# Second layer of a two-layer convolution kernel: four coefficient buffers, earlier window copies, and the 64-channel rest on half of TensorE's rows

**Profile.** One profiled execution on the slowest core, in us unless ns is written; L12 is line 12 of the kernel. 1 busy time (PEld: TensorE's weight loads), 2 busy tenths in 40 slices (PEclk: granted clock), 3 DMA queues, 4 the chain that ended last, 5 costly groups with the idle time before them and its releaser, 6 DMA issues. The chain is left out here.

```text
span 3855.1 us, 61708 instructions
## 1 busy us (share of the span) xinstructions
PE 3439.1 (89%) x20608; PEld 2729.5 (71%) x20608; DVE 3289.7 (85%) x3354; ACT 2851.5 (74%) x3963; POOL 2901.0 (75%) x1289
## 2 busy tenths in 40 slices
PE   0599999999998999999999499998999998999997
PEld 0587777877777777877777378887677665767764
DVE  7689999999999999999999856665788887888888
ACT  0289899999998999998999522226777776777774
POOL 1179898889999998888998655555777776777775
PEclk9999999999999999999999699999999999999998
DMA  9611212122123222212121389993232333233232
GB/s 368 260 65 64 74 66 81 64 74 81 63 86 90 74 70 76 79 65 74 64 73 54 133 294 385 376 385 144 97 147 108 136 146 114 97 135 147 108 121 102
DMA packets 207724, 504.98 MB, mean 131 GB/s; under 512 B 13396, under 2 KB 96356, under 8 KB 207076
## 3 DMA queue, kind: packets, MB, share of 16 engines
q1 hardware_dynamic: 183492, 439.13, 31.2%
q10 hardware_dynamic: 16768, 58.83, 3.8%
q0 software_dynamic: 7200, 3.54, 0.5%
HBM read 310.36 MB, written 155.71 MB: 121 GB/s over the span
## 5 line engine op out<-in xcount | busy, mean ns | idle before, releaser
L904 DVE SCALAR_TENSOR_TENSOR banks<-u,taps,banks 128x1024 f32<-128x1024 f32 x1344 | 1684.1, 1286 | 90.0 <-ACT banks L731 69.9
L855 POOL TENSOR_TENSOR pool_y<-pool_y,product 128x1024 f32<-128x1024 f32 x512 | 1225.9, 2394 | 182.1 <-ACT product L731 125.7
L611 PE MATMUL banks<-x_high,wq_high 128*128 128x512 f32 x1728 | 731.5, 423 | 32.7 <-issue 32.7
L1706 POOL TENSOR_TENSOR p_x<-p_x,f_product 128x1024 f32<-128x1024 f32 (+1 forms) x272 | 616.8, 2268 | 189.4 <-ACT f_product L1618 163.3
L731 ACT ACTIVATE product<-u,taps 128x1024 f32<-128x1024 f32 x640 | 729.4, 1165 | 8.1 <-POOL pool_y L855 8.1
L611 PE MATMUL banks<-x_high,wq_low 128*128 128x512 f32 x1728 | 688.8, 399 | 0.0
L611 PE MATMUL banks<-x_low,wq_high 128*128 128x512 f32 x1728 | 687.7, 398 | 0.0
L1759 DVE SCALAR_TENSOR_TENSOR banks<-f_u,taps,banks 128x1024 f32<-128x1024 f32 (+1 forms) x510 | 626.5, 1228 | 8.9 <-ACT banks L1618 1.2
L720 ACT ACTIVATE u<-banks,bias 128x512 f32<-128x512 f32 x576 | 403.9, 701 | 158.9 <-PE banks L611 158.7
L611 PEld LDWEIGHTS banks<-x_high,wq_high 128*128 128x128 f32 x1728 | 329.6, 191 | 92.0 <-issue 34.6
L611 PEld LDWEIGHTS banks<-x_low,wq_high 128*128 128x128 f32 x1728 | 328.7, 190 | 80.7
(11 more groups left out here) (210 smaller groups left out, 6730.3 us busy)
## 6 DMA issues: line engine op xcount, KB each, us to landing
st_x<-in_x SPq DMA_DIRECT2D x32, 1536.0 KB, 11.4
loaded<-v_scratch SPq DMA_DIRECT2D x32, 1536.0 KB, 15.0
p_x<-in_x SPq DMA_DIRECT2D x32, 1536.0 KB, 16.4
x_scratch<-p_x ACTq DMA_DIRECT2D x32, 1536.0 KB, 13.0
loaded<-x_scratch SPq DMA_DIRECT2D x32, 1536.0 KB, 9.6
p_x<-x_scratch SPq DMA_DIRECT2D x30, 1536.0 KB, 6.8
out<-p_x SPq DMA_DIRECT2D x30, 1536.0 KB, 5.6
a_x<-in_x SPq DMA_DIRECT2D x29, 1536.0 KB, 7.2
```

What stands on the lines that cost most here:

```text
L611: last = nc.tensor.matmul(up[h], w[:, k, t * P:(t + 1) * P], xp[:, s, k, h * HALF:(h + 1) * HALF], start=(k == 0 and i == 0), stop=(k == T ...
L855: nc.gpsimd.tensor_tensor(to, to, product[:, ADDED.index((e, i)) % PRODUCTS], ALU.add).then_inc(pooled, 1)
L904: nc.vector.scalar_tensor_tensor(image(to), shifted(t, tap), taps[:, t, tap:tap + 1], image(acc[d % 2]), ALU.mult, ALU.add).then_inc(done, 1)
L1706: nc.gpsimd.tensor_tensor(to, to, product[:, i % PRODUCTS, 0:height(c) * W], ALU.add).then_inc(pooled, 1)
```

**Timings so far.**

| | before |
|---|---|
| median of 3 runs | 3853.81 us |
| profiled execution | 3856.97 us |
| its span in the profile | 3855.1 us |
| TensorE matmul (PE) busy in the span | 3439.1 us (89%) |
| VectorE (DVE) | 3289.7 us (85%) |
| ScalarE (ACT) | 2851.5 us (74%) |
| GpSimd (POOL) | 2901.0 us (75%) |
| mean granted TensorE clock | 0.979 |

**Task.**

```python
def _L1_conv_ref(x, fft_filter, w_in, w_dw, w_out):   # P = 8
    t = einsum('bchw,oc->bohw', x, w_in)              # 384 -> 384 channels
    tf = rfft2(t in 8x8 blocks) * fft_filter          # filter per channel
    t = irfft2(tf)
    t = conv3x3_depthwise(t, w_dw)
    x1, x2 = t[:, :192], t[:, 192:]
    g = gelu(x1, approximate=False) * x2
    return einsum('bchw,oc->bohw', g, w_out)          # 192 -> 384 channels

x = x + _L0_conv_ref(_gn(x), ...)
x = x + _L1_conv_ref(_gn(x), ...)
```

**Patch.** Everything but the wider weight load of `wo` lies in the second layer.

- `spectra` has four buffers in place of two, and VectorE waits for the back transform of four blocks earlier.
- ScalarE issues the window copy of a block directly behind the pixels' copy, ahead of the centre taps.
- The output weights of the rest are loaded twice, into rows 0 to 63 and 64 to 127, where rows 64 to 127 were zeros. The gated rest is kept in rows 0 to 63 for the first half of the columns and in rows 64 to 127 for the second half. The rest matmuls read 64 rows each.
- ScalarE's GELU of the rest writes into `aside`, and the separate copy into `aside` is gone.
- One output step now makes both halves of one output tile (four float32 matmuls), at three blocks of a slot in place of six. The residual sums come in pairs.
- VectorE's taps, gate, filter and sums, ScalarE's products and GpSimd's additions stand at other places in the slot.

```diff
-                         (wo[:, 0, :], wout[0:P]), (wo[0:REST, 1, :], wout[P:H2]),
+                         (wo[:, 0, :], wout[0:P]), (wo[0:REST, 1, :], wout[P:H2]), (wo[REST:, 1, :], wout[P:H2]),
...
-            PRODUCT_AT = {4: (0, 1, 1), 5: (1, 3, 1), 6: (3, 4, 1), 7: (4, 5, 1), 0: (5, 6, 2), 1: (6, 7, 2), 2: (7, 8, 2)}
-            NORMALISE_AT, HIGH_AT = {0: 0, 2: 1, 3: 2}, {1: 0, 3: 1, 6: 2}
-            GELU_REST_AT, ASIDE_AT, GELU_AT, GATE_AT = 0, 1, 3, 4
-            TAPS_AT = {5: (0, 0, 3, 1), 6: (0, 3, 6, 1), 7: (0, 6, 8, 1), 0: (1, 0, 2, 2), 1: (1, 2, 4, 2), 2: (1, 4, 6, 2),
-                       3: (1, 6, 8, 2)}
-            OUT_AT = {5: (0, 2), 6: (1, 2), 7: (2, 2), 0: (3, 3), 1: (4, 3), 2: (5, 3)}
-            SUM_AT = {6: (0, 2), 7: (1, 2), 0: (2, 3), 1: (3, 3), 2: (4, 3), 3: (5, 3)}
+            PRODUCT_AT = {4: (0, 3, 1), 6: (3, 4, 1), 7: (4, 6, 1), 0: (6, 7, 2), 1: (7, 8, 2)}
+            FIRST_ADDED = 6
+            NORMALISE_AT, HIGH_AT = {0: 0, 2: 1, 3: 2}, {0: 0, 2: 1, 5: 2}
+            GELU_REST_AT, GELU_AT, GATE_AT = 0, 3, 4
+            TAPS_AT = {4: (0, 0, 0, 2, 1), 5: (0, 2, 3, 4, 1), 6: (0, 4, 4, 8, 1),
+                       0: (1, 0, 0, 3, 2), 1: (1, 3, 3, 5, 2), 2: (1, 5, 5, 7, 2), 3: (1, 7, 8, 8, 2)}
+            OUT_AT = {5: (0, 2), 7: (1, 2), 1: (2, 3)}
+            FIRST_SUMS_AT, SUMS_AT, LAST_SUMS_AT = {2: (2, 3)}, {}, {6: (0, 2), 0: (1, 3)}
...
-            spectra = sb("spectra", [P, 2, CH])
+            spectra = sb("spectra", [P, 4, CH])
...
-            aside = xs[0:REST, 2, 2, :]
+            aside = xs[REST:2 * REST, 2, 2, :]
...
-                def project_out(b, c, s, w):
+                def project_out(b, c, s, m):
                     g = b * NC + c
-                    m, h = w // 2, w % 2
                     n = W if tail(c) else HALF
-                    from_ = 0 if tail(c) else h * HALF
-                    if w == 0:
+                    of = slice(m * P, (m + 1) * P)
+                    if m == 0:
                         pe.wait_ge(gated, g + 1)
-                    after(pe, summed, g * OUTS + w - 1)
-                    to = out_ps[w % 2][:, 0:n]
-                    nc.tensor.matmul(to, wo[:, 0, m * P:(m + 1) * P], y[:, s, 0, from_:from_ + n], start=True, stop=False)
-                    nc.tensor.matmul(to, wo[:, 1, m * P:(m + 1) * P], y[:, s, 1, from_:from_ + n],
-                                     start=False, stop=True).then_inc(out_ready, 1)
+                    after(pe, summed, g * OUTS + 2 * m)
+                    for h in range(1 if tail(c) else 2):
+                        nc.tensor.matmul(out_ps[h][:, 0:n], wo[:, 0, of], y[:, s, 0, h * HALF:h * HALF + n], start=True, stop=False)
+                    for h in range(1 if tail(c) else 2):
+                        own = slice(h * REST, (h + 1) * REST)
+                        last = nc.tensor.matmul(out_ps[h][:, 0:n], wo[own, 1, of], y[own, s, 1, h * HALF:h * HALF + n],
+                                                start=False, stop=True)
+                    last.then_inc(out_ready, 1)
...
+                        if transformed(b, k, j - INV_LAG):
+                            write_window(b, k, place(b, odd, 0 if j >= INV_LAG else 1), j - INV_LAG)
                         if j in CENTRE_AT:
...
-                        if transformed(b, k, j - INV_LAG):
-                            write_window(b, k, place(b, odd, 0 if j >= INV_LAG else 1), j - INV_LAG)
...
                             if j == GELU_REST_AT:
                                 act.wait_ge(tapped, (2 * g + 1) * CHAIN)
-                                nc.scalar.activation(y[0:REST, s, 1, 0:n], y[0:REST, s, 1, 0:n], ACT.Gelu
-                                                     ).then_inc(rest_done, 1)
-                            if j == ASIDE_AT:
                                 after(act, gated, g)
-                                nc.scalar.copy(aside[:, 0:n], y[REST:2 * REST, s, 1, 0:n]).then_inc(rest_done, 1)
+                                nc.scalar.activation(aside[:, 0:n], y[0:REST, s, 1, 0:n], ACT.Gelu).then_inc(rest_done, 1)
...
                     dve.wait_ge(coef_ready, p + 1)
-                    after(dve, inv_ready, p - 1)
-                    nc.vector.tensor_tensor(spectra[:, j % 2, :], coef_ps, filt_sb[:], ALU.mult).then_inc(filtered, 1)
+                    after(dve, inv_ready, p - 3)
+                    nc.vector.tensor_tensor(spectra[:, j % 4, :], coef_ps, filt_sb[:], ALU.mult).then_inc(filtered, 1)
...
-                    nc.vector.tensor_tensor(y[0:REST, s, 1, 0:n], y[0:REST, s, 1, 0:n], aside[:, 0:n],
-                                            ALU.mult).then_inc(gated, 1)
+                    m = n if tail(c) else HALF
+                    last = nc.vector.tensor_tensor(y[0:REST, s, 1, 0:m], y[REST:2 * REST, s, 1, 0:m], aside[:, 0:m], ALU.mult)
+                    if not tail(c):
+                        last.then_inc(first_rest, 1)
+                        dve.wait_ge(first_rest, b * C + c + 1)
+                        last = nc.vector.tensor_tensor(y[REST:2 * REST, s, 1, m:n], y[REST:2 * REST, s, 1, m:n], aside[:, m:n],
+                                                       ALU.mult)
+                    last.then_inc(gated, 1)
...
                         if j == GATE_AT and chunk_at(b, k, 2):
                             gate(*chunk_at(b, k, 2), place(b, odd, 2))
-                        if conv and n0 and n0 + 1 < n1:
-                            add_tap(*conv, place(b, odd, back), i, n0 + 1)
+                        add_residuals(b, k, odd, *FIRST_SUMS_AT.get(j, (None, 0)))
+                        for n in range(n0, n1):
+                            if conv:
+                                add_tap(*conv, place(b, odd, back), i, n)
+                        add_residuals(b, k, odd, *SUMS_AT.get(j, (None, 0)))
                         if transformed(b, k, j - COEF_LAG):
                             filter_block(b, k, j - COEF_LAG)
-                        for n in range(n0 + 2 if n0 else n0, n1):
+                        for n in range(n1, n2):
                             if conv:
                                 add_tap(*conv, place(b, odd, back), i, n)
+                        add_residuals(b, k, odd, *LAST_SUMS_AT.get(j, (None, 0)))
```

More of the change, by code:

```diff
@@ L1125, in _ @@
                     last.then_inc(t_scales, 1)
-                pe.wait_ge(f_weights, 16 * 8)
+                pe.wait_ge(f_weights, 16 * 9)
                 nc.tensor.matmul(filter_ps, spread, half_filter, start=True, stop=True).then_inc(filter_ready, 1)
@@ L1163, in _ @@
                 nc.scalar.activation(nt0[:], ssq[:], ACT.Sqrt).then_inc(t_root, 1)
-                act.wait_ge(f_weights, 16 * 8)
+                act.wait_ge(f_weights, 16 * 9)
                 nc.scalar.copy(wi_high[:], wi_raw).then_inc(wi_split, 1)
@@ L1228, in _ @@
                 pool.wait_ge(t_placed_zero, 1)
-                nc.gpsimd.memset(wo[REST:, 1, :], 0.0).then_inc(t_zeroed, 1)
-                pool.wait_ge(t_zeroed, 2)
+                pool.wait_ge(t_zeroed, 1)
                 pool.wait_ge(wi_split, 1)
@@ L1408, in two_layers @@
             freed = sem("f_freed")
-            gated = sem("f_gated")
+            gated, first_rest = sem("f_gated"), sem("f_first_rest")
             out_ready = sem("f_out")
@@ L1540, in transform_back @@
                     for t in range(T):
-                        last = nc.tensor.matmul(inv_ps[:, t * P:(t + 1) * P], spectra[:, j % 2, t * P:(t + 1) * P],
+                        last = nc.tensor.matmul(inv_ps[:, t * P:(t + 1) * P], spectra[:, j % 4, t * P:(t + 1) * P],
                                                 inverse[:], start=True, stop=True)
                     last.then_inc(inv_ready, 1)
-                def project_out(b, c, s, w):
+                def project_out(b, c, s, m):
                     g = b * NC + c
-                    m, h = w // 2, w % 2
                     n = W if tail(c) else HALF
-                    from_ = 0 if tail(c) else h * HALF
-                    if w == 0:
+                    of = slice(m * P, (m + 1) * P)
+                    if m == 0:
                         pe.wait_ge(gated, g + 1)
-                    after(pe, summed, g * OUTS + w - 1)
-                    to = out_ps[w % 2][:, 0:n]
-                    nc.tensor.matmul(to, wo[:, 0, m * P:(m + 1) * P], y[:, s, 0, from_:from_ + n], start=True, stop=False)
-                    nc.tensor.matmul(to, wo[:, 1, m * P:(m + 1) * P], y[:, s, 1, from_:from_ + n],
-                                     start=False, stop=True).then_inc(out_ready, 1)
+                    after(pe, summed, g * OUTS + 2 * m)
[6 more added lines that the diff above has]
+                    last.then_inc(out_ready, 1)
                 def slot(b, k, odd):
@@ L1569, in slot @@
                         if j in OUT_AT:
-                            w, back = OUT_AT[j]
+                            m, back = OUT_AT[j]
```

(34 more changed lines are left out.)

**Estimate beforehand.** TensorE was taken to nearly set the time in the second layer. From 3854 us, 45 us of waits and 35 us of rest matmuls were subtracted, giving about 3775 us, range 3735 to 3825.

**Effect.** New time over old: 1.0359, so slower.

The changed kernel takes 3992.09 us (median of 4 runs, 3981.58 to 4001.56), the kernel before 3854.26 us in the same comparison. The ratio is 1.0359, 95% interval 1.0329 to 1.0390: 138 us slower, where 79 us faster was predicted. The profiled execution took 3981.58 us, its span is 3979.7 us.

The account below looks back on a forecast made before the run.

Parts of the forecast that it names:

- bursts: VectorE, second layer: paired residual sums and two gate operations for one; the reason only about 45 of 96 us were expected back.
- the 96 us of waits: TensorE's idle time, second layer: 35.1 us before forward transforms, 31.4 before back transforms, 29.1 before output matmuls.
- its worst case: Halves do not overlap; paired sums and earlier gate delay filtering 0.5 us per slot beyond the buffers: about 3870 us.
- The slack of VectorE (222 us): Second-layer stretch, VectorE busy 933 of 1155 us: it can follow until slots shrink by well over a tenth.
- 45 us back from TensorE's waits: Waits before transforms and output matmuls: four buffers, earlier window copy, spread taps and earlier gate return about 45 of 96 us.
- 41 us if one pass in four disappeared: Rest matmuls, 384 passes of 0.43 us: halves on separate rows overlap; 41 us gained, 35 taken, part becoming waits for VectorE.
- 83 us: Rest matmuls: the gain if half of the 384 passes disappear through side-by-side halves; none disappearing gives 0.

**Why the prediction was wrong.**

**The main cause.** The changed kernel is 138 us slower because VectorE's residual sums of output tiles 0 and 1 stand behind the filter and four and three taps, while TensorE's next output step needs both output banks empty. With only those two pairs of sums moved to the head of their blocks, the kernel took 3764.6 us instead of 3992.1 us. TensorE's wait for the sums fell from 177.2 to 9.1 us in the trace. The paired steps with late sums alone, put into the kernel before, cost 85 us (3935.5 us in one execution, beside 3850.8 us).

**The cost has two parts.** Between the changed kernel and the one with the sums first, the second layer differs by 224 us in the two traces: 158 us in which TensorE stood, and 66 us in which the same matmuls took longer. The second part goes with the granted clock, which was 0.94 over the changed kernel's second layer and 0.97 with the sums first. In one slot it was 0.66 and 0.57 in the two stretches after the second wait, so part of them ran at the lower of the two levels of 1.2 and 2.4 GHz; there four full-row passes took 2.85 us instead of 1.81. In another slot it was 0.78 and 0.50 after the first wait, and 1.00 after the second. This split is read from the traces; no run held the clock and changed the wait.

**The step that failed.** The prediction said that the paired sums and the gate would put "bursts" on VectorE, let them cost half of the 96 us of waits, and in its worst case 0.5 us a slot. It priced the sums only by how much later the filter would come. It did not ask what the sums release: the wait before the output matmuls, 29 of those 96 us, was to shrink with the others, and it rose to 204 us. Two banks were handed over one at a time before: while VectorE emptied one, TensorE could fill the other. The change makes one step fill both, so there is no second buffer, and what VectorE puts ahead of the sums, beyond TensorE's own work up to the next step, is time in which TensorE stands. The code showed this: steps at blocks 5, 7 and 1, the wait for two sums, sums behind the filter and four or three taps. The durations in the trace of the kernel before (filter 0.55, tap 1.28, sum 0.68 us, and 2.90 us for TensorE's block without an output step) would have given an estimate: 0.55 + 4 x 1.28 + 2 x 0.68 - 2.90 = 4.1 us and, with three taps, 2.9 us a slot. The traced waits are 3.4 and 2.2 us, which over 32 chunks is 179 us. The slack of VectorE (222 us) was used as an argument that it could follow; slack over a stretch says nothing of the order in which an engine does its work.

The Trainium skill, page "TensorEngine Tiling (Array Packing)", section "Performance Considerations", says that tiling speeds up TensorE but not the emptying of PSUM, the memory of the banks. The trace agrees in so far as the 177 us are waits for banks that VectorE had not emptied; but the tiling is not their cause, since with full rows and late sums TensorE still waited 69.5 us for the sums.

**Four buffers, the early window copy and the spread taps: right once the sums come first.** Forecast were 45 us back from TensorE's waits, of 96. Those before the two transforms fell from 66.6 to 24.8 us in the changed kernel, where the late sums hid it. With the sums first the kernel is 86 us faster than the kernel before, and 44 us of that are not the half rows. The idle time on record fell by only 31 us, but it is less than what a wait costs: in the kernel before, the block from 3408.66 to 3413.14 took 4.48 us beside 2.90 us, with 1.19 us of recorded waits. Buffers and copy are only part of the 44 us: undoing both in the kernel with the sums first cost 19.3 us. Only the wait before the forward transform returned then (18.6 to 21 us with four buffers, 46.5 us with two); by the code that is TensorE waiting until VectorE's filter has read the one coefficient bank, and not, as the prediction had it, for filtered coefficients. The wait for the window copy stayed at 4 us with the copy late, so the place of that copy was not needed for it there.

**The half rows: right in size, by a reason half seen.** Forecast were 41 us if one pass in four disappeared, 35 us taken. With all rows again the kernel with the sums first took 42.0 us more. But half of the rest passes disappear, which the forecast had put at 83 us, and a new cost takes half of that gain back; that the two together come out near the 41 us is luck. The four half-row passes of a tile took 1.06 us to the next start (3057.03 to 3058.09); two half-row passes standing alone took 1.05 us (3404.46 to 3405.51), so the second half costs nothing beside the first. A pair of halves costs 2.97 us beside 3.40 us, and that is six passes of 0.43 us, not eight, plus about 0.4 us for the two changes between full and half rows. The price of the changes is seen alone when each half has its own step: one half step cost 2.11 us instead of 1.70, and the kernel took 3880.0 us, 29 us slower than the kernel before, with 43 us of waits left before the output matmuls and the transforms. So half rows pay here only in pairs, and pairs need the sums to come first.

The Trainium skill, page "TensorE: Matmul & The Clock Gate", section "Part 3: Packing small matmuls — row/col tiling", says that matmuls on different row groups run at the same time in the array. By that page two halves should take the time of one; the 1.06 us for both halves beside 1.05 us for one agree.

**The kernel with the sums first meets the forecast.** It took 3764.6 us; 3775 was predicted. Of its 86 us against the kernel before, half rows are 42 and the buffers with the window copy 19. The other 25 us were not taken apart by a run. The traces say of what kind they are: a slot took 36.3 us before and 33.0 us with the sums first. Without any wait it would be 8 x 2.90 + 6 x 1.70 = 33.4 us before and 8 x 2.90 + 3 x 2.97 = 32.1 us now, so the waits of a slot fell from 2.9 to 0.9 us, and of these 2.0 us the run with two buffers and the late window copy (33.9 us a slot) gives back 0.9. The rest is fewer waits too. Whether the new places of the taps, gate and products or the dropped copy into `aside` brought it stays open.

**What to carry to other kernels.**

When two operations are merged that were handed over through two buffers in turn, ask for every consumer how much work stands ahead of the release in its own list: with both buffers in one step, all of it is a wait, less what the producer still has to do before its next such step. Put operations that release a buffer of the fullest engine at the head of the list, and long work that only feeds itself behind them. In this kernel half-row matmuls were worth it when two of them stood behind each other on different rows; alone they cost more than full rows with zeros.

**What the runs showed of the hardware that was not expected.**

- A float32 step of two full-row and two half-row passes cost 2.11 us, four full-row passes 1.70 us; the gap before the weight load was 0.76 us at a change between full and half rows, 0.24 us in the step of full rows alone.
- Two half-row matmuls (four passes) on rows 0 to 63 and 64 to 127, directly behind each other, took 1.06 us together with the change back (3057.03 to 3058.09). One of them alone (two passes) took 1.05 us, and four full-row passes take 1.72 us (3408.56 to 3410.28 in the run with all rows).
- The length of TensorE's wait did not decide by itself whether the granted clock was low behind it. Behind waits of 3.44 us it was 1.00 at 3067.60 and 0.78 at 3409.50; behind waits of 2.2 us it was 0.66 at 3078.80 and 1.00 at 3422.30.
